# Spreading the DMA issues of an attention stage over three engines

## The diff under test

The loads of q, k and the tables are issued by GpSimd, behind its fills of the unit; the two table writes are issued by ScalarE at the end of a unit, behind its copies and exponentials; SyncE keeps the skewed reads and the stores of the context. The waits move with them.

```diff
                 @block.sync
-                        if is_unit(i, w) and is_unit(*ahead(i, w, 2 * TPB)):
-                            slot = (w // TPB + 2) % 4
-                            load_quarter(sp, w % TPB, 2 * i + w // 8 + 1, (w // TPB) % 2, slot, group_loaded[slot])
-                        if isinstance(i, int) and i < 0:
-                            load_quarter(sp, w % TPB, 0, 1, 1, group_loaded[1])
-                        if w % 8 == 0 and is_unit(i, w) and is_unit(*ahead(i, w, 8)):
-                            wait_count(sp, a_made, HB * n)
-                            apart(sp)
-                            load_head(sp, 2 * i + w // 8 + 1, 1 - w // 8, head_loaded[1 - w // 8])
-                        ia, wa = ahead(i, w, A_LEAD)
-                        ib, wb = ahead(i, w, B_LEAD)
-                        if is_unit(ia, wa):
-                            sp.wait_ge(a_copied, HB * (BODY * ia + wa) + HB)
-                            sp.dma_start(written(c2p_d, wa), staged(a_stage, wa % 2, wa % TPB)).then_inc(a_written[wa % 2], 16)
-                        if is_unit(ib, wb):
-                            wait_count(sp, p2c_loaded[wb % TPB], 64 * (4 * ib + wb // TPB))
-                            sp.wait_ge(b_copied_dve, 2 * (BODY * ib + wb) + 2)
-                            sp.wait_ge(b_copied_act, 2 * (BODY * ib + wb) + 2)
-                            sp.dma_start(written(p2c_d, wb), staged(b_stage, wb % 2, wb % TPB)).then_inc(b_written[wb % 2], 16)
...
                 @block.gpsimd
+                        if is_unit(i, w) and is_unit(*ahead(i, w, 2 * TPB)):
+                            wait_count(pool, scores_made, HB * n)
+                            apart(pool)
+                            slot = (w // TPB + 2) % 4
+                            load_quarter(pool, w % TPB, 2 * i + w // 8 + 1, (w // TPB) % 2, slot, group_loaded[slot])
+                        if isinstance(i, int) and i < 0:
+                            load_quarter(pool, w % TPB, 0, 1, 1, group_loaded[1])
+                        if w % 8 == 0 and is_unit(i, w) and is_unit(*ahead(i, w, 8)):
+                            wait_count(pool, a_made, HB * n)
+                            apart(pool)
+                            load_head(pool, 2 * i + w // 8 + 1, 1 - w // 8, head_loaded[1 - w // 8])
...
                 @block.scalar
+                        if is_unit(ia, wa):
+                            act.wait_ge(a_copied, HB * (BODY * ia + wa) + HB)
+                            act.dma_start(written(c2p_d, wa), staged(a_stage, wa % 2, wa % TPB)).then_inc(a_written[wa % 2], 16)
+                        if is_unit(ib, wb):
+                            wait_count(act, p2c_loaded[wb % TPB], 64 * (4 * ib + wb // TPB))
+                            act.wait_ge(b_copied_dve, 2 * (BODY * ib + wb) + 2)
+                            act.wait_ge(b_copied_act, 2 * (BODY * ib + wb) + 2)
+                            act.dma_start(written(p2c_d, wb), staged(b_stage, wb % 2, wb % TPB)).then_inc(b_written[wb % 2], 16)
```

More of the change, by code:

```diff
@@ L657, in wait_count, with written @@
                     eng.wait_ge(semaphore, count)
+            def written(table_d, w):
+                t = w % TPB
+                return table_d[t, 0:P * HB * width(t)].rearrange("(p b x) -> p b x", p=P, b=HB)
             GROUP_LOADS = 16 * (2 * STACK + 1)
@@ L663, in _ @@
                 def _(sp):
-                    def written(table_d, w):
-                        t = w % TPB
-                        return table_d[t, 0:P * HB * width(t)].rearrange("(p b x) -> p b x", p=P, b=HB)
                     def read_skewed(table_d, slot, t, dest, left, done):
```

## The computation

```python
q = split_heads(hidden_states @ Wq + bq)
k = split_heads(hidden_states @ Wk + bk)
v = split_heads(hidden_states @ Wv + bv)
scores = jnp.einsum('bhqd,bhkd->bhqk', q, k) / scale
pos_k = (rel_embeddings @ Wk + bk).reshape(2 * ATT_SPAN, nH, d)
c2p_att = jnp.einsum('bhqd,hpd->bhqp', q, pos_k)
c2p = jnp.take_along_axis(c2p_att, c2p_pos, axis=-1)
p2c_att = jnp.einsum('bhkd,hpd->bhkp', k, pos_k)
p2c = jnp.swapaxes(jnp.take_along_axis(p2c_att, p2c_pos, axis=-1), -1, -2)
scores = scores + (c2p + p2c) / scale
probs = jax.nn.softmax(scores, axis=-1)
ctx = jnp.einsum('bhqk,bhkd->bhqd', probs, v)
```

## Baseline

| what | before |
| --- | --- |
| time, median of 3 runs | 2646.82 us (2645.76 to 2654.8) |
| the profiled execution | 2657.61 us, span 2655.9 us |
| TensorE / VectorE / ScalarE / GpSimd busy | 73% / 61% / 38% / 34% |
| granted TensorE clock, mean | 0.854 |
| packets of SyncE's hardware queue | 272688, 410.29 MB, 50.7% of 16 engines |
| packets of GpSimd's software queue | 16608, 43.44 MB, 6.7% of 16 engines |

### One profiled run, no edit

One profiled execution on the slowest core, in us unless ns is written; L12 is line 12 of the kernel. 1 busy time (PEld: TensorE's weight loads), 2 busy tenths in 40 slices (PEclk: granted clock), 3 DMA queues, 4 the chain that ended last, 5 costly groups with the idle time before them and its releaser, 6 DMA issues. The chain is left out here.

```text
span 2655.9 us, 47030 instructions
## 1 busy us (share of the span) xinstructions
PE 1947.9 (73%) x13556; PEld 1446.8 (54%) x13557; DVE 1627.5 (61%) x3986; ACT 996.6 (38%) x2034; POOL 897.1 (34%) x1082
## 2 busy tenths in 40 slices
PE   6867777777877777777758999785623438999952
PEld 3436666665656666666645666543413416887631
DVE  8946666566666666666666555248774794444444
ACT  3435555555555555555522233233201103333100
POOL 4112222222222222222222222027753005555576
PEclk9978898889889889888879999886765558999986
DMA  4579999898989899999962110000000144446544
GB/s 148 184 237 283 277 292 269 254 287 265 283 269 284 264 279 280 276 275 272 281 182 81 47 51 32 1 0 0 1 0 27 40 190 132 156 153 146 121 129 124
DMA packets 289511, 456.38 MB, mean 172 GB/s; under 512 B 38464, under 2 KB 224368, under 8 KB 289296
## 3 DMA queue, kind: packets, MB, share of 16 engines
q1 hardware_dynamic: 272688, 410.29, 50.7%
q0 software_dynamic: 16608, 43.44, 6.7%
HBM read 236.65 MB, written 216.92 MB: 171 GB/s over the span
## 5 line engine op out<-in xcount | busy, mean ns | idle before, releaser
L947 DVE CUSTOM_DVE_ANT_0 probs<-bank,c2p 128x512 f32<-128x512 f32 x512 | 351.6, 687 | 431.0 <-PE bank L844 211.5
L905 ACT ACTIVATE probs<-probs,neg_max 128x512 f32<-128x512 f32 x512 | 371.6, 726 | 84.0 <-DVE neg_max L947 83.6
L920 ACT COPY a_stage<-bank 128x320 f32<-128x320 f32 (+1 forms) x512 | 211.5, 413 | 425.2 <-PE bank L813 415.1
L956 DVE COPY probsT<-bank 128x512 f32<-128x512 f32 x512 | 351.1, 686 | 14.2 <-PE bank L854 14.1
L854 PE MATMUL bank<-ident,probs 128*128 128x128 f32 x2048 | 339.8, 292 | 3.4 <-ACT probs L905 3.3
L825 PE MATMUL bank<-tab,k 96*128 96x320 bf16 (+1 forms) x512 | 166.2, 325 | 203.1 <-DVE b_stage L899 158.1
L854 PEld LDWEIGHTS bank<-ident,probs 128*128 128x128 f32 x2048 | 281.6, 154 | 16.6 <-issue 4.0
L774 POOL COPY end_c2p<-a_stage 128x4 f32<-128x4 f32 (+1 forms) x128 | 24.7, 193 | 757.5 <-ACT a_stage L920 600.6
L844 PE MATMUL bank<-ident,p2c 128*128 128x128 f32 x1280 | 251.2, 298 | 0.0
L2144 POOL DMA_INDIRECT p_x_tile<-y_d,p_token x160 | 152.5, 953 | 284.0 <-POOLq L1845 162.9
L839 PE MATMUL bank<-k,q 96*128 96x384 bf16 (+1 forms) x512 | 168.2, 329 | 88.4 <-DMA p2c<-p2c_d 61.7
(11 more groups left out here) (265 smaller groups left out, 3689.1 us busy)
## 6 DMA issues: line engine op xcount, KB each, us to landing
p2c_d<-b_stage SPq DMA_DIRECT2D x64, 640.0 KB, 4.9
c2p_d<-a_stage SPq DMA_DIRECT2D x64, 640.0 KB
p2c_d<-b_stage SPq DMA_DIRECT2D x64, 576.0 KB, 5.1
c2p_d<-a_stage SPq DMA_DIRECT2D x64, 576.0 KB
p2c<-p2c_d SPq DMA_DIRECT2D x256, 144.0 KB, 4.3
c2p<-c2p_d SPq DMA_DIRECT2D x256, 144.0 KB, 3.9
o_sorted_d<-p_o_pair SPq DMA_DIRECT2D x80, 256.0 KB, 2.3
k<-k_stack_d SPq DMA_DIRECT2D x192, 64.0 KB
```

The lines of the kernel that those rows point to most:

```text
L905: act.activation(probs[:, w % 2, j, :], probs[:, w % 2, j, :], ACT.Exp, bias=neg_max[:, w % 2, j:j + 1], scale=-1.0).then_inc(exp_done, 1)
L920: act.copy(staged(a_stage, wa % 2, wa % TPB)[:, j, :], bank[A_BANK][:, 0:width(wa % TPB)]).then_inc(a_copied, 1)
L947: dve.tensor_tensor_reduce(probs[:, w % 2, j, :], bank[S_BANKS[(HB * w + j) % 3]][:], c2p[:, w % 2, j, :], -SCALE, LOWEST, ALU.add, ALU.mi ...
L956: dve.tensor_copy(probsT[:, wp % 2, j], bank[T_BANKS[j % 2]][:].rearrange("p (k q) -> p k q", k=TPB)).then_inc(probsT_copied, 1)
```

## On the chip

The edit cost 3.6% of the run time.

The changed kernel takes 2742.19 us (median of ten runs, 2718.59 to 2753.3) against 2644.9 us before, measured beside it: a ratio of 1.0363, 95% interval 1.0332 to 1.0395. It is slower by 3.6%, or 97 us. One more execution, in a slower state of the chip, took 2759.72 us and is left out of the median. The profiled execution has a span of 2740.3 us; attention, from VectorE's first score pass to its last, runs from 185.6 to 1436.6 us, before from 180.3 to 1362.5 us. That is 69 us of the 84 us between the two profiled spans. The gap is 84 and not 97 us because the profiled execution of the kernel before was one of its slower ones, 2657.61 us.

A forecast was written before the change was run, and what follows sets the result against it. The prediction took the DMA engines to bound attention: several queues would win 19 to 25 us of 75 us idle, mixing loads would give some 5 us back, so about 17 us less: 2630 us, between 2575 and 2672 us.

The forecast's parts named there:

- the DMA engines bound attention: Between 200 and 1200 us: DMA engines busy 0.97 and 0.91 of two stretches, moving 283 and 271 GB/s.
- several queues fill a quarter to a third of the DMA engines' idle time: In 1,250 us of attention, mean idle share 6% is 75 us; several queues win 19 to 25 us of it.
- the writes no longer stand ahead of the reads in one queue: On SyncE's queue at a unit's end: the two table writes leave it, with no gain in us given.
- the reads start no sooner: At a unit's end: skewed reads still follow the end of GpSimd's fill, 820.94 after 820.91 us in the unit shown.
- the c2p write goes out a microsecond later: At a unit's end: the c2p write leaves about a microsecond later, behind ScalarE's last copy; no cost given.
- the loads mix with the reads for 5 us: In attention: the moved loads now mix with the skewed reads and give some 5 us back.
- ScalarE's idle time covers its two issues: Per unit, ScalarE gets two issues of 0.35 us, which its idle time covers.
- The way named as the strongest to end slower: q, k and write traffic delays c2p reads 0.7 us in a third of 128 units: 30 us, 2677 us; slower's chance 0.23.

## Review

### Why the prediction was wrong

The main cause of the slowdown is that the two table writes, 1.2 MB in each of 128 units, run through ScalarE's own DMA queue and not through SyncE's, where they keep their place among the skewed reads. With the loads on GpSimd, both writes on SyncE and the c2p write sent at ScalarE's instant, the kernel took 2687.73 us; with two DMAs of 1 KB at ScalarE's places as well, 2683.07 us; with the real writes there, 2742.19 us. That is 54 to 59 of the 97 us. Of the rest, 35 us come from the writes leaving later than a free SyncE sends them, the c2p write by 0.4 us and the p2c write by 0.1 us (2653.11 us with the loads alone moved, 2687.73 us with that delay), and about 10 us from the loads on GpSimd (ratio 1.0035). The terms were timed in different series, so they add up to 99 and not to 97. As ratios to the kernel before, timed beside each, they are 0.021, 0.012 and 0.0035, the first two within some 0.006.

The time is lost because the DMA engines stand nearly empty more often. From 200 to 1200 us they were less than a quarter busy in 20 slices of 1 us before the change, in 22 with the loads alone moved, in 26 with both writes on SyncE at ScalarE's instant, and in 70 in the changed kernel. Late writes alone can do this too: with both sent together from SyncE, 1.23 us behind the last copy (2722.4 us), the slices were 60.

- Forecast: the DMA engines bound attention, at 0.91 to 0.97 busy. This pointed the right way, as changes of order and instant alone moved the time, but it hid what the rate hangs on. The rate fell from 275 to 262 GB/s in 200 to 1200 us with the same bytes to move.
- Forecast: several queues fill a quarter to a third of the DMA engines' idle time, 19 to 25 us. This is the step that failed. Nothing in the rows before said that more queues fill idle time, and they did the opposite: nearly empty slices rose from 20 to 70 in 1000 us. VectorE's wait for c2p rose from 161.5 to 220.2 us in 1100 us. With the writes alone moved, the slices were 88 and the kernel took 2699.93 us.
- Forecast: the writes no longer stand ahead of the reads in one queue. This was stated and given no term. Its other side was left out: what SyncE issues first no longer stands ahead of the writes. With the writes alone moved, q was issued from 604.98 us on, the two writes at 605.14 and 605.65 us, and TensorE got q only at 612.33 us; its wait for q rose from 25.7 to 87.9 us in 1100 us. This example belongs to that kernel: in the changed one GpSimd loads q, and no wait for q is left.
- Forecast: the reads start no sooner. In the mean they do: a unit's c2p reads are issued 4.7 us after the last score pass of the unit two before it, and not 5.7 us. They land at 12.3 us, and not 11.5 us.
- Forecast: the c2p write goes out a microsecond later and this costs nothing. In the mean it goes out sooner: 0.46 us behind the last copy, and 1.34 us before the change. Against a SyncE without loads, which sends it after 0.09 us, ScalarE's delay costs 35 us, and both writes sent together, 1.23 us behind the copy, cost 69 us. The mean before hides that a quarter of the writes went out within 0.03 us; why the late ones hurt less there, with the queue still full of reads, is argued and not shown.
- Forecast: the loads mix with the reads for 5 us. The kernel with the loads alone moved took 2653.11 us, about 10 us more than before, but it is not shown that mixing did it. Its c2p reads land 11.5 us after the last score pass two units before, as they did before the change, though they are issued 1.3 us sooner. That the size is near is as likely luck.
- Forecast: ScalarE's idle time covers its two issues. This held: two small DMAs with the same waits changed nothing (ratios 1.0152 and 1.0154).
- The way named as the strongest to end slower was that traffic takes turns with the reads, for 30 us: a load of 0.7 us in a third of the units. The reads did come later, but the size is a third of the 97 us. It counted the loads, not the 1.2 MB of writes. Its outcome, 2677 us, also lies outside the range that the prediction gave, 2575 to 2672 us.

What the second queue does to the order is consistent with turn-taking. The Trainium skill, "DMA: Bandwidth & Descriptors", section "Queues, rings and completion order", says that each DMA engine goes round robin between the queues that have work for it, and takes a whole packet, which can hold several rows, before it goes to the next queue. The trace with the writes alone moved agrees: between one load of q and the next pass the 128 rows of a whole write, eight on each engine against one row of the load, and from 607 to 610 us the writes moved 1.02 MB and everything on SyncE's queue 0.13 MB. No run shows how such turns make the engines run empty in the changed kernel, where q is not waited for. The same page, section "Issuing engines are not separate DMA queues", says that issuing from several engines saves issue time alone, as all of it runs on the same 16 DMA engines. The runs agree that no rate is won, and show that time can be lost: 273 GB/s with the writes in SyncE's queue, 262 with them in ScalarE's.

Some things stay open. Holding the writes until the next unit's c2p reads had landed should have given the reads their place back, but the kernel took 2755.48 us, since the writes went out 3.7 us late and the reads behind them waited 102.4 us; so it is not shown that the order alone would recover the time. The p2c write alone in ScalarE's queue cost only about 11 us (2663.68 against 2653.11 us), far from half, and left the nearly empty slices at 22: why the second write there costs so much more than the first was not found. Sending it earlier from ScalarE, 0.03 us behind the copy, left the kernel at 2740.35 us. And part of the loss may pass through TensorE's clock: the mean granted clock fell from 0.854 to 0.842 and TensorE's busy time rose from 1947.9 to 1974.3 us. No run separates this, but it doesn't decide between the kernels: with both writes on SyncE at ScalarE's instant the granted clock was 0.846 in a span of 2691.7 us, in the changed kernel 0.842 in 2740.3 us.

### What to carry to other kernels

Where one queue carries both urgent and patient transfers, its issue order is a priority, and spreading the issues over engines gives that up. Before you move a transfer to another engine, list for each one who waits for it next and how long it may take; move what is small (the loads here, 10 us) and leave large writes in the queue of the reads. Send a large write as soon as its data is ready: here a delay of 0.4 us in each of 128 units cost 35 us. And don't take idle DMA time as room that more queues would fill; count it after the change as well.

### What the runs showed of the hardware

- The skewed reads cost more DMA time per byte than the table writes. After the change they have queues of their own. From 200 to 1200 us:

```profile
q1 hardware_dynamic: 121116, 110.07, 49.7%
q10 hardware_dynamic: 29572, 127.98, 33.8%
```

110.07 MB, mostly reads, take 49.7% of the 16 engines' time, and 127.98 MB of writes take 33.8%: 0.45% a megabyte against 0.26%, with packets of 0.9 KB and 4.3 KB in the mean (megabytes over packets).

- Two hardware queues did not share the DMA engines evenly by bytes: with the writes alone moved, where a q load met a write, each DMA engine passed one row of 4 KB of the load and then eight rows of 4.6 or 5 KB of the write, and from 607 to 610 us the writes' queue moved 1.02 MB and the other 0.13 MB.
- The median time from issue to landing of the c2p reads says little about the kernel's time: it is 3.6 us with the writes alone moved (2699.93 us) and 5.2 us with the loads alone moved (2653.11 us), where the reads are also issued sooner.
- ScalarE sends a DMA without waiting for its own running instruction: in the changed kernel the c2p write is issued at 801.43 us, while the exponential of 800.89 us runs (0.73 us). This issue takes 0.33 us, and small ones added to its stream cost nothing that could be measured.
